# The biases of a self attention's projections as one more matmul per group of columns, in a fused decoder layer on one core

## The chip, the cores and the metric

One Trainium2 chip, one of its cores. The metric is the device time of one execution in microseconds (us): the median of 3 runs.

## The reference, cut to what matters

A decoder layer over x of 8 batches x 128 rows x 256 (f32): self attention with 32 query and 8 key heads of 64, cross attention over a context with 16 heads of 8, and a gated feed-forward part of 1,024 with ternary weights, each behind a layer norm and added to x. What the change touches is the front of the self attention:

```python
q = (x @ Wq.T + bq).reshape(B, S, NUM_HEADS, HEAD_DIM).transpose(0, 2, 1, 3)
k = (x @ Wk.T + bk).reshape(B, S, NUM_KV, HEAD_DIM).transpose(0, 2, 1, 3)
v = (x @ Wv.T + bv).reshape(B, S, NUM_KV, HEAD_DIM).transpose(0, 2, 1, 3)
q = apply_rope(q)    # halves x1, x2 -> x1*cos - x2*sin, x2*cos + x1*sin
k = apply_rope(k)
...
scores = einsum('bkgsd,bktd->bkgst', qg, k) * SCALE * key_weights, causal
a = softmax(scores); o = (a @ v) @ Wo.T + bo
```

Here x is the layer-normed input, the biases are drawn at random (not zero), and the rotation depends on the row.

## The kernel before

One batch after the other goes through four chains of steps: S (self attention), K (the cross attention's keys, queries and row maxima), C (its softmax and output) and F (feed-forward). They are software-pipelined: a turn of the loop works on S of batch i, K of batch i-1, C and F of batch i-2, and Q, the front of S (layer norm, transposed x, the first group of columns, the first rotation) of batch i+1. The loop has 5 turns (i = 2 to 6). Ahead of it run a list FIRST (S of batch 0, Q of batch 1, and the chain W, the preparation of weights and tables) and a list for S of batch 1, K of batch 0 and Q of batch 2; behind it one more for S of batch 7, then END and LAST without S. Each of these lists is an order written out by hand, and every engine runs through the same list, doing in that order those steps in which it has a part (`run`). Engines meet by semaphores alone, so what stands in an engine's queue behind a waiting step waits too.

Groups of columns: the concatenated weights of k, v and q have 3,072 columns, in 6 groups of 512: group 0 is k, 1 is v, 2 to 5 are q. `s_qkv` (L404) computes one group for the 128 rows of a batch: 6 matmuls of 512 columns in f16, since x and the weights are each split into a high and a low f16 part (high x high, high x low, low x high) over two halves of the 256 inputs. The weights are scaled by WS = 64, and 1/64 is taken back in the tables.

What follows a group:
- `s_rope` (VectorE, L684): two multiplications from PSUM, by cos into `rot`, and with swapped halves by sin into `rot_b`. r = 0 is k, r = 1 to 4 are the groups of q. For q the tables `cq`, `sq` hold the scale and the heads' weights as well.
- `s_bias` (GpSimd, L1052 and L1054): adds the bias to `rot_b`, then `rot_b` to `rot`. Since the rotation is done by then, the bias must be rotated as well ("turned"): for each row of the batch and each group, 128 x 512 values in `rowb`.
- `s_high` (ScalarE, L945) and `s_low` (VectorE for k, GpSimd for q, L316): the high and low f16 parts; then TensorE's transposes (L418) and the scores.
- `s_v_out` (VectorE, L672): the values, PSUM times 1/64 plus bias.

The turned biases are made once, in FIRST: `w_turn` (VectorE, L825 to L829), two multiplications, an addition and a scaling for each of five groups. The raw biases come by a DMA that repeats a row of 3,488 numbers on all 128 partitions. The same list prepares the weights: `w_high_w` (ScalarE, L922) and `w_low_w` (VectorE, L835) split a group of w_qkv, `w_tables` (L849) makes the tables, `w_masks` (L856 to L861) the masks, `high_o` and `low_o` (L927, L841) split w_o, `w_sums` and `w_ternary` (L932, L879, L881) make the ternary weights.

Of the kernel before, what the change touches and what calls it, by code (L numbers as in the profile page):

```python
# [6 lines left out]
F32 = mybir.dt.float32  # L7
F16 = mybir.dt.float16
# [7 lines left out]
P = 128  # L16
# [6 lines left out]
T = D  # L23
# [15 lines left out]
for _n, _w in (("ident", P), ("causal", P), ("cos", HD), ("sin", HD), ("xk_cos", T), ("xk_sin", T),  # L39
               ("xq_cos", T), ("xq_sin", T), ("kcol", 1), ("selsum", P)):  # L40
    C32[_n] = (_at, _at + _w)
    _at += _w
# [7 lines left out]
R_KW, R_K = 0, NH  # L50
R_V = R_K + NKV * HD
R_BO = R_V + NKV * HD
R_Q = R_BO + D
R_XBV = R_Q + NH * HD
# [5 lines left out]
    qkv_ps=6, rope_mul=10, biased=5, roped=5, hi=5, lo=5, kswap=1, v_sb=1,  # L60
# [56 lines left out]
S.transpose_x S.ln_stats S.bias0 S.bias1 S.ln_apply S.low_xn S.qkv0 W.high_w0 W.low_w0 W.turn0 S.rope0 S.high0  # L117
W.tables W.high_w1 W.low_w1 W.high_w2 S.low0 S.low1 S.qkv1 S.qkv2 S.keep_x W.low_w2 W.turn1 S.rope1 W.high_w3
S.transpose0 S.transpose1 S.v_out W.low_w3 W.turn2 W.high_w4 S.rope2 S.bias2 W.low_w4 S.bias3 W.turn3 W.high_w5 S.qkv3
S.rope3 S.high1 S.high2 S.transpose2 W.low_w5 S.high3 S.qkv4 S.qkv5 S.scores0 W.masks S.low2 W.turn4 S.low3 S.rope4  # L120
# [38 lines left out]
def build(nc, x, ctx, mask_n, mask_t, w_qkv, w_o, rows, cols, xw, xwo, w_up, w_gate, w_down, c32, c16, out):  # L159
    with ExitStack() as st:  # L160
# [9 lines left out]
        rowb = sb("rowb", [P, WROW])  # L170
        colb = sb("colb", [P, 5])
# [7 lines left out]
        sq = sb("sq", [P, NH, HD])  # L179
        stage = ffw[:].rearrange("p w n -> p (w n)").rearrange("p (c n) -> p c n", c=NCH)  # L180
# [79 lines left out]
        def scores_bank(b, h):  # L260
# [11 lines left out]
        tabs, turned, ones_set, zeroed, nbs, ffsum, totals, scales, terns, pool_set, flagged = (  # L272
            sem(n) for n in ("tabs", "turned", "ones_set", "zeroed", "nbs", "ffsum", "totals", "scales", "terns", "pool_set", "flagged"))
# [95 lines left out]
        def _(pe):  # L369
# [278 lines left out]
        def _(dve):  # L648
# [165 lines left out]
            def w_turn(_, r):  # L814

                at = R_K if r == 0 else R_Q + 512 * (r - 1)
                if r == 0:
                    dve.wait_ge(d_first, 32)
                    dve.wait_ge(d_row1, 16)
                    a, b = (t[:].rearrange("p g t -> p (g t)").bitcast(F32) for t in (qaug, kst))  # L820
                else:
                    dve.wait_ge(d_row, 32)
                    a, b = kz[:, r - 1].rearrange("p j t -> p (j t)").bitcast(F32), oT[:, (r - 1) // 2, 2 * ((r - 1) % 2):2 * ((r - 1) % 2) + 2].rearrange("p n j s -> p (n j s)").bitcast(F32)
                for to, x, by in factors(r, rowb[:, at:at + 512], a, b):
                    v.tensor_tensor(to, x, by, ALU.mult).then_inc(turned, 1)  # L825
# [17 lines left out]
            def w_tables(_, n):  # L843
                dve.wait_ge(d_first, 32)
                dve.wait_ge(d_row1, 16)
# [31 lines left out]
            def w_ternary(_, n):  # L877
# [17 lines left out]
                W=dict(low_w=w_low_w, low_o=w_low_o, tables=w_tables, turn=w_turn, masks=w_masks, scales=w_scales, ternary=w_ternary))  # L895
# [9 lines left out]
        def _(act):  # L905
            a = nc.scalar
            act.dma_start(rowb[:, 0:R_Q], rows[:, 0:R_Q].to_broadcast([P, R_Q])).then_inc(d_row1, 16)
            act.dma_start(k16[:, 0:2 * P], c16[:, 0:2 * P]).then_inc(d_first, 16)
            act.dma_start(rowb[:, R_Q:], rows[:, R_Q:].to_broadcast([P, WROW - R_Q])).then_inc(d_row, 16)
# [97 lines left out]
            def f_high(b, n):  # L1007
# [8 lines left out]
                W=dict(high_w=w_high_w, high_o=w_high_o, sums=w_sums))  # L1016
# [7 lines left out]
        def _(pool):  # L1024
            g_ = nc.gpsimd
            g_.memset(mt[:], 0.0).then_inc(zeroed, 1)
# [12 lines left out]
            def s_keep_x(b, _):  # L1039

                pool.wait_ge(x_in, b * 16 + 16)
                pool.wait_ge(d_row1, 16)
                wait(pool, "x1", b, 0)
                g_.tensor_tensor(xres[:], x_sb[:], rowb[:, R_BO:R_BO + D], ALU.add).then_inc(sg["xres"], 1)

            def s_bias(b, r):

                wait(pool, "rope_mul", b, 2 * r + 2)
                if type(b) is int and b == 0:
                    pool.wait_ge(turned, 4 * r + 4)  # L1050
                at = R_K if r == 0 else R_Q + 512 * (r - 1)
                g_.tensor_tensor(rot_b[:, r % 2, :], rot_b[:, r % 2, :], rowb[:, at:at + 512], ALU.add).then_inc(sg["biased"], 1)  # L1052
                wait(pool, "biased", b, r + 1)
# [32 lines left out]
            pool.wait_ge(turned, 20)  # L1086
# [5 lines left out]
def constants():  # L1092
# [25 lines left out]
    put("xq_sin", sinx * scale)  # L1118
    row = np.arange(P)
# [55 lines left out]
```

## Time and profile before

| | before |
|---|---|
| runs (us) | 664.88, 670.73, 671.13 |
| median (us) | 670.73 |
| the profiled execution's span (us) | 663.2 |
| busy: TensorE / VectorE / ScalarE / GpSimd | 84% / 71% / 56% / 40% |
| granted TensorE clock, mean | 0.956 |
| batch 1's first own group of columns starts (us) | 104.8 |
| the loop's first turn starts (us) | about 156 |
| one turn of the loop (us) | 67.7 |

PE is TensorE's matmuls, PEld its loads of weights, DVE is VectorE, ACT is ScalarE, POOL is GpSimd, SP is SyncE; L404 is line 404 of the kernel. A chain of waits is followed back from the last instruction to what released it. "x12" stands for 12 instructions merged into a row. A matmul's duration is modelled to the end of its pipeline; matmuls overlap, so the distance between starts says what each costs.

### The profile page before, as it was taken

The page shows a single profiled execution, that of the slowest core. Times are in us where ns is not written, and L with a number is a line of the kernel's source. Part 1 is how long each engine was busy: PE and PEld are TensorE (multiplying, and loading weights), DVE is VectorE, ACT ScalarE, POOL GpSimd, SP SyncE. Part 2 cuts the span into 40 slices and gives each one's busy share as a digit, 9 for nine tenths or more (in the row PEclk, how much of TensorE's full clock was granted, in tenths as well). Part 3 has the DMA queues.
Part 4 walks back from the last instruction along what each step waited for, and adds up shares of the span by engine and source line. Part 5 has one row for each costly group of instructions (what it writes and reads, how often), then busy time and mean ns, then how long its engine had stood idle before and what let it go on. Part 6 is the DMA issues. An engine that isn't in the chain of part 4 may idle for free.

```text
span 663.2 us, 13070 instructions
## 1 busy us (share of the span) xinstructions
PE 557.4 (84%) x4066; PEld 340.6 (51%) x4066; DVE 469.2 (71%) x1298; ACT 371.4 (56%) x991; POOL 268.3 (40%) x256
## 2 busy tenths in 40 slices
PE   1344765689999999999999999999999999886874
PEld 0113442455467545764676457645774476434434
DVE  3798685588479857985699569956995688459233
ACT  1236941693679357935794578457854785442422
POOL 1367263733743374236523653255334631001010
PEclk9965897799999999999999999999999999999997
DMA  8332300000000000000000000000000000000000
GB/s 315 141 134 86 113 1 8 1 10 10 2 9 3 17 0 5 3 16 0 0 8 8 8 0 8 8 8 0 8 8 2 1 10 10 1 2 2 9 1 9
DMA packets 6667, 16.38 MB, mean 25 GB/s; under 512 B 865, under 2 KB 4193, under 8 KB 5857
## 3 DMA queue, kind: packets, MB, share of 16 engines
q1 hardware_dynamic: 5184, 11.73, 5.0%
q10 hardware_dynamic: 1440, 4.08, 1.7%
q8 instruction: 27, 0.44, 0.3%
q14 instruction: 16, 0.12, 0.1%
HBM read 14.77 MB, written 1.05 MB: 24 GB/s over the span
## 4 chain that ended last, share of the span: by engine, by line
PE 54%; DVE 14%; POOL 13%; issue 12%; ACT 5%; DMA 1%; POOLq 0%; SPq 0%; DVEq 0%; ACTq 0%
PE PS L584 8%; PE PS L450 7%; PE PS L404 7%; PE PS L438 4%; PE PS L617 4%; POOL rot_b L1052 4%; DVE xnm L760 3%; POOL qs L316 3%; PE PS L532 3%; POOL rot L1054 3%; PE PS L569 3%; PE PS L461 3%; POOL ffw L1077 2%; PE PS L430 2%; PE PS L625 2%
## 5 line engine op out<-in xcount | busy, mean ns | idle before, releaser
L992 ACT ACTIVATE ffw<-PS 128x512 f32<-128x512 f32 x128 | 73.4, 596 | 93.4 <-PE PS L584 50.9
L778 DVE RECIPROCAL ffw<-PS 128x256 f32<-128x256 f32 x32 | 56.2, 1758 | 97.7 <-PE PS L591 97.6
L1067 POOL TENSOR_TENSOR ex<-ex,rinv 128x512 f32<-128x512 f32 x64 | 66.2, 1039 | 130.8 <-DVE rinv L708 130.8
L584 PE MATMUL PS<-ffw,vaug 128*32 128x256 f32 x512 | 105.7, 385 | 0.9 <-ACT ffw L992 0.9
L404 PE MATMUL PS<-wqkv,xnT 128*128 128x512 f16 x288 | 77.5, 416 | 33.7 <-DVE wqkv L835 24.7
L960 ACT ACTIVATE ex<-sm,nmax 128x128 f32<-128x128 f32 x256 | 99.8, 399 | 0.3 <-DVE nmax L702 0.2
L760 DVE TENSOR_REDUCE xnm<-PS 128x2 f32<-128x512 f32 x128 | 82.7, 682 | 5.6 <-PE PS L532 5.4
L1052 POOL TENSOR_TENSOR rot_b<-rot_b,rowb 128x512 f32<-128x512 f32 x40 | 55.5, 1387 | 54.1 <-DVE rot_b L684 53.8
L404 PEld LDWEIGHTS PS<-wqkv,xnT 128*128 128x128 f16 x288 | 28.0, 104 | 71.3 <-issue 35.0
L702 DVE CUSTOM_DVE_ANT_0 sm<-PS,k 128x128 f32<-128x128 f32 x256 | 57.9, 285 | 7.1 <-PE PS L430 5.8
L1077 POOL TENSOR_TENSOR ffw<-ffw 128x256 f32<-128x256 f32 x32 | 23.3, 728 | 94.8 <-DVE ffw L778 94.8
L584 PEld LDWEIGHTS PS<-ffw,vaug 128*32 128x32 f32 x512 | 38.2, 109 | 44.6 <-issue 11.9
L1054 POOL TENSOR_TENSOR rot<-rot,rot_b 128x512 f32<-128x512 f32 x40 | 55.8, 1394 | 3.1
L450 PE MATMUL PS<-pT,v_sb 128*64 128x512 f32 x128 | 55.2, 618 | 0.0
L967 ACT COPY pT<-PS 128x512 f32<-128x512 f32 x64 | 37.2, 581 | 30.9 <-PE PS L438 17.3
L960 ACT ACTIVATION_READ_ACCUMULATOR ex<-sm,nmax 128x1 f32 x256 | 50.3, 196 | 0.0
L569 PE MATMUL PS<-qaug,kz 128*128 128x256 f16 x256 | 44.1, 276 | 5.5 <-issue 1.5
L316 POOL TENSOR_TENSOR qs<-rot,qs 128x512 f16<-128x512 f32 x32 | 38.8, 1213 | 23.5 <-ACT qs L945 23.4
L461 PE MATMUL PS<-wo,oT 128*128 128x256 f16 x384 | 45.9, 273 | 1.1 <-DVE oT L720 0.7
L438 PE MATMUL PS<-k,ex 128*128 128x128 f32 x256 | 41.1, 285 | 4.3 <-POOL ex L1067 2.5
L532 PE MATMUL PS<-kz,qst 128*128 128x256 f16 x256 | 39.3, 274 | 6.0 <-DVE xnm L760 3.0
L430 PE MATMUL PS<-kT,qT 128*128 128x128 f16 x512 | 40.2, 227 | 3.8 <-ACT qT L951 3.1
(125 smaller groups left out, 994.6 us busy)
## 6 DMA issues: line engine op xcount, KB each, us to landing
ffw<-in_w_qkv SPq DMA_DIRECT2D x6, 512.0 KB, 12.7
ffw<-in_w_o SPq DMA_DIRECT2D x2, 1024.0 KB, 6.1
rowb<-in_rows ACTq DMA_DIRECT2D x1, 1088.0 KB, 9.6
x_sb<-in_x SPq DMA_DIRECT2D x8, 128.0 KB, 2.0
ffw<-in_w_down SPq DMA_DIRECT2D x1, 1024.0 KB, 4.8
ffw<-in_w_up SPq DMA_DIRECT2D x1, 1024.0 KB, 4.7
ffw<-in_w_gate SPq DMA_DIRECT2D x1, 1024.0 KB, 4.9
ctx_sb<-in_ctx SPq DMA_DIRECT2D x8, 128.0 KB, 2.1
```

Of the source, the lines that this page charges most:

```text
L404: last = mm(QB[n % 3], xnT[:, a, k, :], wqkv[:, w, n, k, :], start=((k, a, w) == parts[0]), stop=((k, a, w) == parts[-1]))
L438: last = nc.tensor.transpose(A[2][:, j * P:(j + 1) * P], ex[:, g % 2, j, :], ident)
L450: mm(A[3][HD * e:HD * e + HD, :], v_sb[:, g * HD:(g + 1) * HD], pT[:, g % 2, :], start=True, stop=True).then_inc(sg["pv"], 1)
L461: last = mm(A[1][:, 0:D], oT[:, a, n, j, :], wo[:, w, n, j, :], start=(n == 0 and j == 0 and m == 0), stop=(n == NPAIR - 1 and j == GRP - ...
L569: last = mm(dst, k, qaug[:, h // XJ, :], start=True, stop=True)
L584: last = mm(Bk[hg % 2][32 * j:32 * j + 32, 0:T], vaug[:, m, h, :], xpT[:, h % 2, m, :], start=(m == 0), stop=(m == TB - 1))
L760: v.tensor_reduce(xnm[:, h // XJ, h % XJ, :], scores_bank(b, h).rearrange("p (m t) -> p m t", m=TB), AX.X, ALU.min).then_inc(sg["xmax"], 1)
L960: a.activation(ex[:, g % 2, j, :], sm[:, g % 2, j, :], ACT.Exp, bias=nmax[:, h:h + 1], scale=-1.0, accum_out=ssum[:, h:h + 1]).then_inc(sg ...
L992: a.activation(ffw[:, 0, 512 * (h % 2):512 * (h % 2) + 512], Bk[2 + h % 2], ACT.Exp, scale=-1.0).then_inc(sg["xexp"], 1)
L1052: g_.tensor_tensor(rot_b[:, r % 2, :], rot_b[:, r % 2, :], rowb[:, at:at + 512], ALU.add).then_inc(sg["biased"], 1)
L1054: g_.tensor_tensor(rot[:, r % 2, :], rot[:, r % 2, :], rot_b[:, r % 2, :], ALU.add).then_inc(sg["roped"], 1)
L1067: g_.tensor_tensor(ex[:, g % 2], ex[:, g % 2], r, ALU.mult).then_inc(sg["normed"], 1)
```

## The change

The bias is added ahead of the rotation, by TensorE: each group gets a seventh matmul, whose stationary operand `ones16` is 128 x 128 ones and whose moving operand `brow` holds in row 0 the high f16 part of 64 x bias, in row 1 the low part, and zeros in the other 126 rows. So the 10 additions and multiplications that follow lose their bias: GpSimd's addition at L1052 goes (L1054 stays), `s_v_out` only scales, and the whole of `w_turn` goes.

What is new once, at the start: two memsets on GpSimd (`brow`, 128 x 3,072 f16, and `ones16`); a DMA of the 3,072 biases to two partitions (`b32`, in a place that the ternary weights use later); on ScalarE `w_bias_hi`, first in the list, which writes -64 x bias, rounded to f16, to row 0 and 64 x bias to row 1; and on VectorE `w_bias`, behind `ln_apply` and ahead of `low_xn`, which turns that into the high part in row 0 and the remainder in row 1. TensorE waits for `w_bias` between a group's sixth and seventh matmul. The repeated row in `rowb` shrinks from 3,488 to 416 numbers, `w_tables` and `keep_x` wait for it, and `w_sums` waits for `w_bias` too.

```diff
 FIRST
-S.transpose_x S.ln_stats S.bias0 S.bias1 S.ln_apply S.low_xn S.qkv0 W.high_w0 W.low_w0 W.turn0 S.rope0 S.high0
+W.bias_hi S.transpose_x S.ln_stats S.bias0 S.bias1 S.ln_apply W.bias S.low_xn S.qkv0 W.high_w0 W.low_w0 S.rope0 S.high0
...
                 for k, a, w in parts:
-                    last = mm(QB[n % 3], xnT[:, a, k, :], wqkv[:, w, n, k, :], start=((k, a, w) == parts[0]), stop=((k, a, w) == parts[-1]))
-                last.then_inc(sg["qkv_ps"], 1)
+                    mm(QB[n % 3], xnT[:, a, k, :], wqkv[:, w, n, k, :], start=((k, a, w) == parts[0]), stop=False)
+                pe.wait_ge(brow_set, 1)
+                mm(QB[n % 3], ones16[:], brow[:, n * 512:(n + 1) * 512], start=False, stop=True).then_inc(sg["qkv_ps"], 1)
...
-                v.scalar_tensor_tensor(out=v_sb[:], in0=QB[1], scalar=1.0 / WS, in1=rowb[:, R_V:R_V + 512],
-                                       op0=ALU.mult, op1=ALU.add).then_inc(sg["v_sb"], 1)
+                v.tensor_scalar(v_sb[:], QB[1], 1.0 / WS, None, ALU.mult).then_inc(sg["v_sb"], 1)
...
-            def w_turn(_, r):
...
+            def w_bias(_, n):
+
+                dve.wait_ge(brow_hi, 1)
+                v.scalar_tensor_tensor(out=brow[0:2, :], in0=b32, scalar=c("bsel")[0:2, 1:2], in1=brow[0:2, :],
+                                       op0=ALU.mult, op1=ALU.subtract).then_inc(brow_set, 1)
...
-            act.dma_start(rowb[:, 0:R_Q], rows[:, 0:R_Q].to_broadcast([P, R_Q])).then_inc(d_row1, 16)
+            act.dma_start(b32, brows.to_broadcast([2, NQKV])).then_inc(d_row1, 16)
             act.dma_start(k16[:, 0:2 * P], c16[:, 0:2 * P]).then_inc(d_first, 16)
-            act.dma_start(rowb[:, R_Q:], rows[:, R_Q:].to_broadcast([P, WROW - R_Q])).then_inc(d_row, 16)
+            act.dma_start(rowb[:], rows.to_broadcast([P, WROW])).then_inc(d_row, 16)
...
+            def w_bias_hi(_, n):
+
+                act.wait_ge(d_row1, 16)
+                act.wait_ge(d_first, 32)
+                act.wait_ge(brow_zero, 2)
+                a.activation(brow[0:2, :], b32, ACT.Identity, scale=c("bsel")[0:2, 0:1]).then_inc(brow_hi, 1)
...
+            g_.memset(brow[:], 0.0).then_inc(brow_zero, 1)
+            g_.memset(ones16[:], 1.0).then_inc(brow_zero, 1)
...
                 wait(pool, "rope_mul", b, 2 * r + 2)
-                if type(b) is int and b == 0:
-                    pool.wait_ge(turned, 4 * r + 4)
-                at = R_K if r == 0 else R_Q + 512 * (r - 1)
-                g_.tensor_tensor(rot_b[:, r % 2, :], rot_b[:, r % 2, :], rowb[:, at:at + 512], ALU.add).then_inc(sg["biased"], 1)
-                wait(pool, "biased", b, r + 1)
                 g_.tensor_tensor(rot[:, r % 2, :], rot[:, r % 2, :], rot_b[:, r % 2, :], ALU.add).then_inc(sg["roped"], 1)
...
-            pool.wait_ge(turned, 20)
             g_.memset(kz[:], 0.0).then_inc(zeroed, 1)
```

The other steps of the lists keep their places; the five `W.turn` steps are taken out of FIRST.

## Rows read from the trace of the kernel before

**Rows 1.** The page: busy time by engine, and the chain that ended last.

```profile
PE 557.4 (84%) x4066; PEld 340.6 (51%) x4066; DVE 469.2 (71%) x1298; ACT 371.4 (56%) x991; POOL 268.3 (40%) x256
...
PE 54%; DVE 14%; POOL 13%; issue 12%; ACT 5%; DMA 1%; POOLq 0%; SPq 0%; DVEq 0%; ACTq 0%
```

**Rows 2.** Windows by stage: stretch, length, busy time of each engine (instructions).

```profile
core 0: us, PE busy (x) PEld busy (x) DVE busy (x) ACT busy (x) POOL busy (x), PEclk, DMA share, GB/s
0.00:104.80 104.80, 47.40 (x257) 25.33 (x258) 78.30 (x154) 45.27 (x105) 48.03 (x36) 0.83 0.34 125
104.80:156.00 51.20, 40.26 (x278) 25.17 (x279) 33.62 (x122) 29.19 (x91) 26.91 (x26) 0.91 0.02 7
295.50:363.20 67.70, 65.91 (x509) 41.34 (x510) 51.66 (x157) 44.07 (x122) 31.36 (x32) 1.00 0.02 6
498.60:566.30 67.70, 64.64 (x504) 41.05 (x502) 48.58 (x149) 43.59 (x121) 28.21 (x28) 1.00 0.02 6
```

**Rows 3.** TensorE's waits in one turn: who for whom, us, times, longest.

```profile
PE PS L596 <- POOL ffw L1077: 1.0, 1, 1.0
```

**Rows 4.** Chain of waits (start, us, what), head and loop; last, L404's matmul durations.

```profile
27.55 5.21 PE PS L404 x12
...
295.48 2.71 PE PS L404 x12
...
L404 PE MATMUL PS<-wqkv,xnT x288: 376/379/634, 13.9 to 515.0; 128*128 128x512 f16 x144
```

**Rows 5.** Timeline of ScalarE in the head: start, us, instruction, idle before and releaser.

```profile
6.25 1.28 ACT L937 ACT_TABLE_LOAD   x1 [6.25 <-issue]
...
11.47 1.06 ACT L922 ACTIVATE wqkv<-ffw 128x1024 f16<-128x1024 f32 x1 [1.95 <-DMA ffw<-in_w_qkv]
...
70.78 1.92 ACT L932 ACTIVATE tern<-ffw 128x2048 f16<-128x2048 f32 x1
```

**Rows 6.** Timeline of VectorE in the head.

```profile
9.55 0.42 DVE L677 TENSOR_TENSOR xnT<-PS,xnT 128x256 f16<-128x256 f32 x1 [1.25 <-ACT xnT L937]
...
16.68 0.69 DVE L684 TENSOR_TENSOR rot<-PS,k 128x512 f32<-128x512 f32 x1 [0.51 <-PE PS L404]
...
17.89 2.28 DVE L849 SCALAR_TENSOR_TENSOR cq<-k,rowb 128x2048 f32<-128x2048 f32 x1
20.09 3.35 DVE L849 SCALAR_TENSOR_TENSOR sq<-k,rowb 128x2048 f32<-128x2048 f32 x1
...
36.42 1.75 DVE L825 TENSOR_TENSOR kz<-rowb,cq 128x512 f32<-128x512 f32 x1
...
41.12 0.68 DVE L684 TENSOR_TENSOR rot<-PS,cq 128x512 f32<-128x512 f32 x1
...
50.30 1.49 DVE L856 TENSOR_SCALAR nbn<-qst 128x512 f16<-128x512 int32 x1
...
54.46 0.69 DVE L861 TENSOR_REDUCE small<-nbn 128x1 f32<-128x512 f16 x1
...
57.76 0.68 DVE L684 TENSOR_TENSOR rot<-PS,cq 128x512 f32<-128x512 f32 x1
...
67.89 2.29 DVE L841 SCALAR_TENSOR_TENSOR wo<-ffw,wo 128x2048 f16<-128x2048 f32 x1
```

**Rows 7.** Timeline of GpSimd: bias additions in the head and the first of batch 1.

```profile
18.05 3.24 POOL L1052 TENSOR_TENSOR rot_b<-rot_b,rowb 128x512 f32<-128x512 f32 x1 [10.20 <-DVE rot_b L684]
...
59.12 1.26 POOL L1052 TENSOR_TENSOR rot_b<-rot_b,rowb 128x512 f32<-128x512 f32 x1 [3.61 <-DVE rot_b L684]
...
90.87 2.25 POOL L1052 TENSOR_TENSOR rot_b<-rot_b,rowb 128x512 f32<-128x512 f32 x1
...
110.51 1.27 POOL L1052 TENSOR_TENSOR rot_b<-rot_b,rowb 128x512 f32<-128x512 f32 x1 [5.69 <-DVE rot_b L684]
```

**Rows 8.** Timeline of TensorE: last transposes of batch 0, batch 1's groups, its last transposes.

```profile
64.94 1.03 PE L418 MATMUL PS<-k,qs 128*128 128x128 f16 x8 [6.58 <-POOL qs L316]
...
104.78 5.43 PE L404 MATMUL PS<-wqkv,xnT 128*128 128x512 f16 x18 [7.37 <-DVE tern L881]
...
127.03 1.01 PE L418 MATMUL PS<-k,qs 128*128 128x128 f16 x8 [1.19 <-ACT qT L951]
```

More of the change, by code:

```diff
@@ L38 @@
 _at = 0
-for _n, _w in (("ident", P), ("causal", P), ("cos", HD), ("sin", HD), ("xk_cos", T), ("xk_sin", T),
+for _n, _w in (("ident", P), ("causal", P), ("cos", HD), ("sin", HD), ("bsel", 2), ("xk_cos", T), ("xk_sin", T),
                ("xq_cos", T), ("xq_sin", T), ("kcol", 1), ("selsum", P)):
@@ L49 @@
 NQKV = (NH + 2 * NKV) * HD
[L50 to L54, printed above, removed]
+R_KW, R_BO = 0, NH
+R_XBV = R_BO + D
 WROW = R_XBV + P
@@ L116 @@
 FIRST = [parsed(word) for word in """
-S.transpose_x S.ln_stats S.bias0 S.bias1 S.ln_apply S.low_xn S.qkv0 W.high_w0 W.low_w0 W.turn0 S.rope0 S.high0
-W.tables W.high_w1 W.low_w1 W.high_w2 S.low0 S.low1 S.qkv1 S.qkv2 S.keep_x W.low_w2 W.turn1 S.rope1 W.high_w3
-S.transpose0 S.transpose1 S.v_out W.low_w3 W.turn2 W.high_w4 S.rope2 S.bias2 W.low_w4 S.bias3 W.turn3 W.high_w5 S.qkv3
-S.rope3 S.high1 S.high2 S.transpose2 W.low_w5 S.high3 S.qkv4 S.qkv5 S.scores0 W.masks S.low2 W.turn4 S.low3 S.rope4
+W.bias_hi S.transpose_x S.ln_stats S.bias0 S.bias1 S.ln_apply W.bias S.low_xn S.qkv0 W.high_w0 W.low_w0 S.rope0 S.high0
+W.tables W.high_w1 W.low_w1 W.high_w2 S.low0 S.low1 S.qkv1 S.qkv2 S.keep_x W.low_w2 S.rope1 W.high_w3
+S.transpose0 S.transpose1 S.v_out W.low_w3 W.high_w4 S.rope2 S.bias2 W.low_w4 S.bias3 W.high_w5 S.qkv3
+S.rope3 S.high1 S.high2 S.transpose2 W.low_w5 S.high3 S.qkv4 S.qkv5 S.scores0 W.masks S.low2 S.low3 S.rope4
 S.mask0 S.mask1 S.bias4 W.high_o0 S.transpose3 W.low_o0 W.high_o1 S.transpose4 S.exp0 S.scores1 S.high4 S.exp1
@@ L156, with build @@
 """.split()]
-def build(nc, x, ctx, mask_n, mask_t, w_qkv, w_o, rows, cols, xw, xwo, w_up, w_gate, w_down, c32, c16, out):
+def build(nc, x, ctx, mask_n, mask_t, w_qkv, w_o, rows, brows, cols, xw, xwo, w_up, w_gate, w_down, c32, c16, out):
     with ExitStack() as st:
@@ L170, in build @@
         rowb = sb("rowb", [P, WROW])
+        brow = sb("brow", [P, NQKV], F16)
+        ones16 = sb("ones16", [P, P], F16)
         colb = sb("colb", [P, 5])
@@ L179, in build @@
         sq = sb("sq", [P, NH, HD])
+        b32 = tern[:].rearrange("p w n -> p (w n)").bitcast(F32)[0:2, :]
         stage = ffw[:].rearrange("p w n -> p (w n)").rearrange("p (c n) -> p c n", c=NCH)
@@ L271, in build @@
         d_ffw = [sem(f"d_ffw{n}") for n in range(3)]
-        tabs, turned, ones_set, zeroed, nbs, ffsum, totals, scales, terns, pool_set, flagged = (
-            sem(n) for n in ("tabs", "turned", "ones_set", "zeroed", "nbs", "ffsum", "totals", "scales", "terns", "pool_set", "flagged"))
+        tabs, brow_zero, brow_hi, brow_set, ones_set, zeroed, nbs, ffsum, totals, scales, terns, pool_set, flagged = (
+            sem(n) for n in ("tabs", "brow_zero", "brow_hi", "brow_set", "ones_set", "zeroed", "nbs", "ffsum", "totals", "scales", "terns", "pool_set", "flagged"))
         passed = sem("passed")
@@ L844, in w_tables @@
                 dve.wait_ge(d_first, 32)
-                dve.wait_ge(d_row1, 16)
+                dve.wait_ge(d_row, 32)
                 kw = rowb[:, R_KW:R_KW + NH].rearrange("p (h o) -> p h o", o=1).to_broadcast([P, NH, HD])
@@ L894, in _ @@
                        low=f_low, out=f_out),
-                W=dict(low_w=w_low_w, low_o=w_low_o, tables=w_tables, turn=w_turn, masks=w_masks, scales=w_scales, ternary=w_ternary))
+                W=dict(low_w=w_low_w, low_o=w_low_o, tables=w_tables, bias=w_bias, masks=w_masks, scales=w_scales, ternary=w_ternary))
             run(steps, FIRST, S=0, W=0, Q=1)
@@ L1015, in _ @@
                 F=dict(transpose_x=f_transpose_x, tanh=f_tanh, high=f_high),
-                W=dict(high_w=w_high_w, high_o=w_high_o, sums=w_sums))
+                W=dict(bias_hi=w_bias_hi, high_w=w_high_w, high_o=w_high_o, sums=w_sums))
             run(steps, FIRST, S=0, W=0, Q=1)
@@ L1041, in s_keep_x @@
                 pool.wait_ge(x_in, b * 16 + 16)
-                pool.wait_ge(d_row1, 16)
+                pool.wait_ge(d_row, 32)
                 wait(pool, "x1", b, 0)
@@ L1118, in constants @@
     put("xq_sin", sinx * scale)
+    put("bsel", np.array([[-WS, 0.0], [WS, WS]] + [[0.0, 0.0]] * (P - 2), f))
     row = np.arange(P)
@@ L1158 @@
         w_o=a["L0_attn_Wo"].T.reshape(NPAIR, 2, GRP, HD, D).transpose(1, 3, 0, 2, 4).reshape(P, 2, NPAIR // 2 * GRP * D),
-        rows=np.concatenate([a["L0_attn_key_weights"], a["L0_attn_bk"], a["L0_attn_bv"], a["L0_attn_bo"], a["L0_attn_bq"],
-                             a["L0_xattn_bv"]])[None],
+        rows=np.concatenate([a["L0_attn_key_weights"], a["L0_attn_bo"], a["L0_xattn_bv"]])[None],
+        brows=np.concatenate([a["L0_attn_bk"], a["L0_attn_bv"], a["L0_attn_bq"]])[None],
         cols=np.stack([xbq, xbq[perm], xbk, xbk[perm], a["L0_xattn_bo"]], 1),
```

17 lines of the change are left out of this document (2 added, 15 removed).

## The prediction

> **What bounds the kernel now.** I read the page first. TensorE is busy for 84% of the span and holds 54% of the chain that ended last; VectorE holds 14%, GpSimd 13% [rows 1]. An average like this hides stages, so the second view is the windows by stage [rows 2]. Up to 104.8 us (the head: batch 0 together with the weight preparation) TensorE is busy for only 47.4 of 104.8 us and VectorE for 78.3: the head is a chain through VectorE, GpSimd and ScalarE. From 104.8 to 156 us (batch 1 enters) TensorE is busy for 40.3 of 51.2. From there on it is full: one turn of the loop lasts 67.7 us and TensorE works 65.9 of them; in the stretch in which batch 7 is the self attention's last, 64.6 of 67.7. The third view is TensorE's waits inside one turn, which are headed by 1.0 us for GpSimd's L1077 [rows 3]; the busy time leaves 0.8 us for all others. L1077 is the scaling of the cross attention's output, which follows a reciprocal on VectorE, not the bias additions. So a turn of the loop is set by TensorE's own work, and no addition at L1052 is waited for there.
>
> **The loop: what is added.** Each group of 512 columns gets a seventh matmul, 128x512 in f16. The added one has the shape of its neighbours, with another stationary operand to load. In the chain, 12 such matmuls lie 2.71 us long (226 ns each) where TensorE is warm, and 12 lie 5.21 us long (434 ns) in the head [rows 4]. I take 217 ns for a warm one (between the 226 and the 213 ns that 512 columns take at the higher clock level, 2.4 GHz, which the loop is granted throughout [rows 2]); its bounds are nothing (if it slipped into a wait) and 434 ns. The loads of weights lie under the matmuls already. All six groups of a batch stand in dense stretches, none ahead of the one wait of 1.0 us, and that wait follows TensorE's own sums, so it moves along with them. The loop runs 5 turns (batches 2 to 6) with 6 groups each, and batch 7's stretch has 5 more: 35 x 0.217 = 7.6 us more. What goes in these stretches (the L1052 addition of 1.27 us, five times a batch, on GpSimd with 31.4 us busy of 67.7 [rows 2]) is hidden and gives nothing. The value path's addition becomes a scaling of the same 512 values read from PSUM; I cost that at no change, as VectorE has 16 us of idle time in a turn [rows 2].
>
> **The very start: what is added.** ScalarE ends its table load at 7.5 us [rows 5], and the first thing in its order is now the conversion of 3,072 biases on two partitions. 1,024 elements take it 1.06 us and 2,048 take 1.92 [rows 5], so 3,072 take 2.8: to 10.3. The copy of the transposed x and the first weight's high part follow, by 11.7, where the latter ended at 12.5 before [rows 5]. VectorE then makes the low row. The same operation takes it 2.29 us for 2,048 elements [rows 6], so some 3.4 for 3,072: 10.4 to 13.8. Behind it on VectorE wait xnT's low part (0.42 us [rows 6]) and the first weight's low part (1,024 elements, so 1.2), to 15.3. TensorE then needs 7 cold matmuls, 3.2 us with the drain. So rope0 starts at 18.6 and not at 16.68 [rows 6]: 1.9 us lost. The two new memsets stand first on GpSimd, which had waited idle for the first variance, and ScalarE needs them only at 7.5 us: nothing. The biases' loads shrink, which brings x and the weights in earlier, but the bias chain above ends later than they do: nothing either.
>
> **The head: what is removed.** The five turnings of the bias (four VectorE operations each; turning 2 takes from 36.42 to rope2 at 41.12, 4.7 us [rows 6]) and one of two GpSimd operations of each rotation. I walked the head on with the order as it is written:
> - GpSimd's addition at 18.05 takes 3.24 us while VectorE works on the tables [rows 7]; alone it takes 1.27. One addition less pays for the 1.9 us: the tables (2.28 and 3.35 us [rows 6]) start at 19.8 and end at 25.4, low_w1 starts there and not at 26.3, and groups 1 and 2 start at 26.7 and not at 27.55 [rows 4]. They have two cold matmuls more (0.87), so rope1 starts at 32.8, as before. Gain so far: 0.
> - low_w3 stays as it is; group 3 ends at 39.6 with its seventh matmul and turning 2 is gone: rope2 at 39.6 for 41.12 [rows 6], 1.5 us. Turning 3 goes too: group 4 ends at 45.1, rope3 starts at 45.2, gain 2.8. The masks' preparation (50.30 to the end of L861's reduction, 4.8 us [rows 6]) then runs from 47.5 to 52.3, and with turning 4 gone rope4 starts there for 57.76 [rows 6]: 5.5 us. The last bias addition before the queries' last transposes (1.26 us at 59.12 [rows 7]) goes as well, but ScalarE, which must first do the weights and the exponentials, gives some of it back. The last transposes start at about 59.7 for 64.94 [rows 8]: gain 5.3 (bounds 3.5 and 6.5).
> - From there to 90 us the same chain of exponentials, with nothing changed in it, is moved by 5.3. Then batch 1's first addition (2.25 us at 90.87 [rows 7]) goes ahead of the keys, their swap and the third ternary weight; part is lost because kz's memset moves up against the swap. I take 1.7 us: batch 1's matmuls start at 97.8 for 104.78 [rows 8], gain 7.0 in all.
> - From 104.8 on batch 1's rotations queue on GpSimd, and four additions of 1.27 us go there (the first of them in [rows 7]), 5.1 us. The low part of r=3 would be ready 4.4 us earlier; but ScalarE's copies and exponentials are next, and TensorE has a few more matmuls ahead of them: the transposes at 127.03 [rows 8] come 3.5 us earlier. Gain 10.5 us by 156.
>
> The Trainium skill (SBUF — State Buffer, section Who interferes with whom) says that a VectorE instruction with two SBUF inputs holds up a GpSimd instruction that reads SBUF, and the reverse. The 3.24 us of [rows 7] beside the tables, against 1.26, agree. By that each removed turning also speeds up GpSimd; where it bears, my walk has it.
>
> **The sum.** 7.6 - 10.5 = -2.9 us on the profiled 663.2, so 660.3. The three runs shown are 664.88, 670.73 and 671.13; the profiled execution lies 1.1% under their median, and I carry the ratio over: 670.73 x 660.3 / 663.2 = 667.8 us.
>
> **The rivals.**
> 1. The head gives back more: the removed pieces count in full. Turnings 2 to 4 at up to 4.7 us each are 14.1, and the additions on the path 3.24 + 1.26 + 2.25 + 4 x 1.27 = 11.8 [rows 6, 7], so at most 25.9 - 1.9 = 24 us; with the loop's 7.6 that is -16.4: 646.8 in the profile, 654 as median. For it: the head is latency-bound, nearly everything in it queues. Against it: the masks, ScalarE's in-order work and the cold TensorE come next within 1 to 2 us. It is over 1% from a head gain of 14.3 us on.
> 2. Slower: the seventh matmul costs more than its columns. It stands behind a wait of its own (for the bias rows) in the middle of a group and reads another stationary operand. If TensorE let its pipe run dry there, each would cost its whole duration (a modelled 376 ns at least [rows 4]) and an exposed load of weights (81 ns, 41.34 us for 510 loads [rows 2]), 0.46 us: 35 x 0.46 = 16.0, less 10.5 gives +5.5: 668.7, as median 676. It decides against the change from 0.30 us a piece on (10.5 / 35), and is over 1% (6.7 us) slower from 0.49. Against it: the groups before are parted by waits too and lie against each other without a gap.
> 3. Nothing is left of the gain: ScalarE's queue (weights, copies, exponentials) absorbs the head's gain down to some 5 us. 7.6 - 5 = +2.6: 665.8, as median 673. For it: ScalarE already holds 2 us or so of what GpSimd's gain would be in my walk. Against it: rope4 is 5.5 us earlier on VectorE alone.
> 4. The seventh matmul costs half of its columns' time, because it overlaps with its neighbours or slips into small waits: 35 x 0.108 = 3.8, less 10.5 is -6.7, 656.5 and as median 664.0. It would need matmuls that lie closer than the 226 ns of [rows 4]; nothing in the trace has that. The Trainium skill (TensorE: Matmul & The Clock Gate, section Back-to-back issue gap) would have it so: it gives some 131 ns for such a matmul in a sustained stream of loads and matmuls, by which the loop's price would be an estimated 4.6 us.
>
> **How the numbers follow.** Forecast 0.48, rival 1 0.24, rival 2 0.08, rival 3 0.16, rival 4 0.04. The forecast's own range, head gain 7 to 14 us, is 664 to 671. For 8 in 10 I take 658 (a head gain of 20 us) to 675. About 1% is what a measurement of this kernel can tell from no change. Faster by over 1% (under 664): rival 1 and the lower edge of the forecast and of rival 4, 0.28. Slower by over 1%: rival 2 and a bit of rival 3, 0.10. Within 1%: 0.62.
>
> **What would show it.** The loop's turn should be 69.0 us for 67.7 (6 x 0.217 more); 67.7 would say that the matmuls are hidden, 70.4 that rival 2 holds. Batch 1's groups should start near 98 us and the loop near 146 for 156. rope0 should start at 18.6. If rope4 comes well before 52 us or batch 1's groups before 93, rival 1 holds; if they come after 101, rival 3. TensorE's waits in the loop should still be one of 1.0 us behind L1077's counterpart and next to nothing else.

## The result, and the profile after

Four runs of each kernel on one chip: after 682.66 us median (681.81 to 684.95), before 670.2 us (664.88 to 671.13). The ratio over all the runs is 1.0225, 95% interval 1.0186 to 1.0263: the change makes the kernel about 2.2% slower (the two medians alone give 1.019). Executions of before lie between 664.8 and 671.1 us, the longer ones at lower granted clocks (0.941 to 0.951, the shortest at 0.956 and 0.961), so its median differs from one measurement to the next and every ratio below is to the runs of before made beside it. The profiled execution has a span of 680.4 us, where before has 663.2: 17.2 us more.

The page of after, with what answers to [rows 1] (busy times, the shares of the chain) and the packets on the queue that fetches instructions:

```profile
PE 574.2 (84%) x4114; PEld 345.9 (51%) x4114; DVE 453.2 (67%) x1279; ACT 373.6 (55%) x992; POOL 214.0 (31%) x218
...
q8 instruction: 63, 1.03, 0.6%
...
PE 58%; issue 17%; DVE 12%; POOL 6%; ACT 6%; ACTq 1%; POOLq 0%; DVEq 0%
```

"Issue", time in which an engine waited for nothing that the profile shows, holds 17% of the chain instead of 12%. The same line of queue 8 on the page of before:

```profile
q8 instruction: 27, 0.44, 0.3%
```

The head got shorter, as the change meant it to. VectorE's timeline of after answers to [rows 6], its first row is `w_bias`:

```profile
10.79 3.40 DVE L817 SCALAR_TENSOR_TENSOR brow<-tern,k,brow 2x3072 f16<-2x3072 f32 x1 [4.04 <-ACT brow L923]
...
18.98 0.69 DVE L684 TENSOR_TENSOR rot<-PS,k 128x512 f32<-128x512 f32 x1 [3.33 <-PE PS L406]
...
33.24 0.69 DVE L684 TENSOR_TENSOR rot<-PS,cq 128x512 f32<-128x512 f32 x1 [4.04 <-PE PS L406]
...
40.17 0.69 DVE L684 TENSOR_TENSOR rot<-PS,cq 128x512 f32<-128x512 f32 x1 [3.21 <-PE PS L406]
...
45.40 0.69 DVE L684 TENSOR_TENSOR rot<-PS,cq 128x512 f32<-128x512 f32 x1 [2.81 <-PE PS L406]
...
52.40 0.68 DVE L684 TENSOR_TENSOR rot<-PS,cq 128x512 f32<-128x512 f32 x1
```

TensorE's timeline of after, the counterpart of [rows 8] (last transposes of batch 0, first own group of batch 1, last transposes of batch 1 and the first scores behind them):

```profile
59.91 0.82 PE L419 MATMUL PS<-k,qs 128*128 128x128 f16 x6 [4.85 <-POOL qs L316]
...
97.18 2.72 PE L404 MATMUL PS<-wqkv,xnT 128*128 128x512 f16 x6 [4.80 <-issue]
...
116.53 0.62 PE L419 MATMUL PS<-k,qs 128*128 128x128 f16 x8 [2.22 <-POOL qs L316]
116.99 0.61 PE L431 MATMUL PS<-kT,qT 128*128 128x128 f16 x8
```

The same scores in before:

```profile
127.83 1.06 PE L430 MATMUL PS<-kT,qT 128*128 128x128 f16 x8
```

The gain in the head is there. To see where more than that went, one needs a mark in every turn. The eight small matmuls of the cross attention (`PS<-k,mt`) stand once in each, right at its end. TensorE's timeline of before, the first, second and sixth mark (a turn of the loop lies between one mark and the next) and the one that ends batch 7's stretch:

```profile
159.49 0.62 PE L548 MATMUL PS<-k,mt 128*128 128x128 f16 x8 [0.21 <-DVE mt L766]
...
227.10 0.62 PE L548 MATMUL PS<-k,mt 128*128 128x128 f16 x8 [0.22 <-DVE mt L766]
...
498.01 0.62 PE L548 MATMUL PS<-k,mt 128*128 128x128 f16 x8 [0.22 <-DVE mt L766]
...
565.25 0.62 PE L548 MATMUL PS<-k,mt 128*128 128x128 f16 x8 [0.22 <-DVE mt L766]
```

The windows of after from mark to mark (stretch, length, busy time of each engine, granted clock, DMA): five turns, batch 7's stretch, and the rest.

```profile
147.26:216.16 68.90, 67.09 (x515) 42.01 (x515) 51.72 (x157) 44.06 (x122) 25.13 (x26) 1.00 0.03 8
216.16:290.36 74.20, 68.91 (x515) 42.45 (x515) 51.69 (x157) 44.05 (x122) 25.12 (x26) 0.98 0.03 7
290.36:362.71 72.35, 67.25 (x514) 42.00 (x514) 51.70 (x157) 44.07 (x122) 25.13 (x26) 1.00 0.02 7
362.71:436.57 73.86, 68.93 (x514) 42.45 (x514) 51.70 (x157) 44.05 (x122) 25.13 (x26) 0.98 0.03 7
436.57:511.80 75.23, 69.83 (x514) 42.63 (x515) 51.71 (x157) 44.06 (x122) 25.14 (x26) 0.95 0.02 7
511.80:580.10 68.30, 65.37 (x505) 41.13 (x506) 49.05 (x150) 43.19 (x120) 23.40 (x24) 1.00 0.02 6
580.10:680.40 100.30, 76.01 (x464) 41.55 (x464) 46.56 (x86) 32.56 (x64) 8.01 (x12) 0.90 0.01 4
```

The first turn lasts 68.9 us, 1.3 more than before's, as much as six more matmuls were forecast to cost. Turns two to five last 72.4 to 75.2 us. Batch 7's stretch, nearly the same work written out behind the loop, is back at 68.3. What parts the slow turns from the two others is that they are entered by a jump back. TensorE's timeline of after at those places:

```profile
216.16 0.62 PE L549 MATMUL PS<-k,mt 128*128 128x128 f16 x8 [0.21 <-DVE mt L766]
...
220.25 2.23 PE L404 MATMUL PS<-wqkv,xnT 128*128 128x512 f16 x6 [3.48 <-issue]
...
290.36 0.62 PE L549 MATMUL PS<-k,mt 128*128 128x128 f16 x8 [0.21 <-DVE mt L766]
294.28 1.46 PE L404 MATMUL PS<-wqkv,xnT 128*128 128x512 f16 x6 [3.30 <-issue]
...
440.79 2.72 PE L404 MATMUL PS<-wqkv,xnT 128*128 128x512 f16 x6 [3.59 <-issue]
```

At the first matmul of a turn TensorE stands idle for 3.1 to 3.6 us, four times (3.48, 3.30, 3.13, 3.59: 13.5 us in all), and waits for no semaphore. Behind three of the stops (3.48, 3.13 and 3.59 us of idle) the granted clock falls for a while, behind the one of 3.30 it does not: behind the fourth, six matmuls last 2.72 us, at 1.2 GHz, where they last 1.46 at 2.4 GHz. The busy time of these three turns is 68.9, 68.9 and 69.8 us for 67.2, some 6 us in all.

The books, against before: up to the loop's first mark 147.26 - 159.49 = -12.2; five turns 364.5 - 338.5 = +26.0, of which 6.5 are matmuls, 13.5 stops and 6.0 the clock; batch 7's stretch 68.3 - 67.2 = +1.1; the rest 100.3 - 98.0 = +2.3 (at a granted clock of 0.90 for 0.93). Sum +17.2.

The trace of queue 8 points to the cause. Its packets in the loop's later turns, by the DMA view of before from 232 to 500 us, and of after from 220 to 490:

```profile
q8 instruction: 1, 0.02, 0.0%
```

```profile
q8 instruction: 32, 0.52, 0.8%
```

Each packet is 16,384 bytes (1.03 MB in 63). The one packet of before lies behind the loop: between its marks at 227.1 and 498.0 there is none. So before fetches its loop once and then runs it from what TensorE holds, while after fetches it anew in each of turns two to five, 9 packets a time; 4 x 9 = 36 is the whole difference between 63 and 27. The two part in the first turn already, ahead of any jump. From the first mark to the second, before and after:

```profile
q8 instruction: 6, 0.10, 0.6%
```

```profile
q8 instruction: 7, 0.11, 0.8%
```

The Trainium skill (Runtime: NRT & Kernel Launch, section Instruction fetch mechanics) says that TensorE's instruction memory holds 128 KiB, or 2,048 instructions, refilled in blocks of 16 KiB (256 instructions), and that a taken branch to a target outside the current window of two such blocks waits for a fetch. The packets' size and the stops of after at its jumps agree with it; before's jump back, over more than six blocks, has no stop. The same section says that this memory is no cache from which a loop gains and that fetching is hidden by the pace of the instructions; the trace of before, with no packet in 271 us of loop, and the stops of after contradict both here, and the measurement decides.

### The profile page after: what moved, and what is told of

The parts are those of the page before. It is cut to its first block, busy times and chain, and to the rows that moved or that the text cites. A ratio compares the mean times of both kernels' runs of the same rounds, so it can differ in the third digit from the quotient of the medians.

```text
span 680.4 us, 13103 instructions
## 1 busy us (share of the span) xinstructions
PE 574.2 (84%) x4114; PEld 345.9 (51%) x4114; DVE 453.2 (67%) x1279; ACT 373.6 (55%) x992; POOL 214.0 (31%) x218
## 3 DMA queue, kind: packets, MB, share of 16 engines
q8 instruction: 63, 1.03, 0.6%
## 4 chain that ended last, share of the span: by engine, by line
PE 58%; issue 17%; DVE 12%; POOL 6%; ACT 6%; ACTq 1%; POOLq 0%; DVEq 0%
PE PS L404 9%; PE PS L585 8%; PE PS L451 7%; PE PS L618 4%; PE PS L439 4%; DVE xnm L760 3%; PE PS L533 3%; PE PS L462 3%; PE PS L570 3%; PE PS L626 3%; PE PS L431 2%; POOL ffw L1071 2%; ACT ex L957 2%; PE PS L597 2%; POOL rot L1048 2%
## 5 line engine op out<-in xcount | busy, mean ns | idle before, releaser
L404 PE MATMUL PS<-wqkv,xnT 128*128 128x512 f16 x288 | 84.6, 438 | 42.4 <-DVE wqkv L824 22.5
L404 PEld LDWEIGHTS PS<-wqkv,xnT 128*128 128x128 f16 x288 | 29.2, 108 | 83.7 <-issue 53.9
L684 DVE TENSOR_TENSOR rot<-PS,cq 128x512 f32<-128x512 f32 x32 | 21.7, 680 | 53.8 <-PE PS L406 53.5
L316 POOL TENSOR_TENSOR qs<-rot,qs 128x512 f16<-128x512 f32 x32 | 37.4, 1168 | 44.6 <-ACT qs L942 44.4
L439 PE MATMUL PS<-k,ex 128*128 128x128 f32 x256 | 40.2, 280 | 4.8 <-POOL ex L1061 3.0
```

Of the source, the lines that this page charges most:

```text
L439: last = nc.tensor.transpose(A[2][:, j * P:(j + 1) * P], ex[:, g % 2, j, :], ident)
```

## The experiments

In the built program I counted TensorE's instructions, each load of weights and each matmul for itself. The loop's body has 1,689 before and 1,701 after (two more for each of 6 groups), and it starts later in after, since 13 groups stand ahead of it (26 instructions). In blocks of 256 it runs from 5.81 to 12.40 before and from 5.91 to 12.55 after. (Position 5.81 is instruction 1,486 of TensorE's program.) So two explanations are at hand: the body's length, or its place. An untaken branch ahead of the loop moves it without a change to what the loop executes. Two of the waits written in it come to one instruction of the built program, so 384 waits are 192 instructions, 0.75 of a block.

**The loop of after, moved.**

```diff
             hidden["any"] = pe.value_load(flag[0:1, 0:1])
+            with pe.If(hidden["any"]):
+                for _ in range(384):
+                    pe.wait_ge(terns, 3)
             rounds(pe, steps)
```

> The changed kernel plus 192 TensorE instructions that are never executed (they stand in a branch that is not taken, ahead of the loop), so that the loop's code lies 192 instructions, 0.75 of a fetched block, later. What the trace of the changed kernel shows: in every turn some 9 blocks of 16 KB of TensorE's code are fetched, and at the jump back TensorE stands still for 3.1 to 3.6 us, four times, after which the clock is low for a while; the kernel before fetches nothing in its turns 2 to 5. Theory (position): whether the loop stays in TensorE's instruction memory depends on how many 16 KB blocks it touches, and that on where its code starts; with the pad it touches one fewer. Then no fetch after the first turn, turn 69.0 us, whole span about 661 (19.5 us less), ratio to the kernel before 0.997. Rival (length): the body of 1,701 instructions for 1,689 is too long wherever it lies: span about 680 as without the pad. Rival (price of the matmul): the seventh matmul costs more than its columns: no change by a pad either.

Measured: 660.65 us against 665.52 for before, ratio 0.9914 (0.9882 to 0.9946), 22 us less than the kernel after. The page's queue 8 and TensorE's timeline at the jump into the third turn:

```profile
q8 instruction: 28, 0.46, 0.3%
```

```profile
284.22 0.62 PE L549 MATMUL PS<-k,mt 128*128 128x128 f16 x8 [0.22 <-DVE mt L769]
284.81 1.46 PE L404 MATMUL PS<-wqkv,xnT 128*128 128x512 f16 x6
286.10 0.38 PE L406 MATMUL PS<-brow,ones 128*128 128x512 f16 x1
286.32 1.46 PE L404 MATMUL PS<-wqkv,xnT 128*128 128x512 f16 x6
```

The stop is gone, all five turns last 68.9 to 69.1 us, and the instructions that run in them are those of after. The loop's loss lay in where the code lies. The seventh matmul follows the sixth without a gap: from 284.81 to 286.32 a group of seven takes 1.51 us, 216 ns for each.

**The loop of before, moved** by 128 waits (start 6.06) and by 384 (start 6.56), with the same edit:

> The kernel before, not changed but for 64 TensorE instructions that are never executed, ahead of the loop: its loop's code starts 64 instructions later (the change itself moved it by 26). Theory (position): the unchanged loop now touches one block more and is fetched again in each turn: 4 stalls of 3.1 to 3.6 us and the low clock behind them, span 663 + 15 to 20, about 680, ratio 1.02 to 1.03. Rival (length), rival (price of the matmul): span 663, ratio 1.00.

> The kernel before with 192 such instructions that are never executed. Control of the pad itself: by the position theory the loop starts early in a block again and stays resident: span 663, ratio 1.00. If dead code ahead of the loop costs time by itself, this one is slower as well, and more than the one with 64.

Measured: 689.95 us, ratio 1.036 (1.0314 to 1.0406), and 691.11 us, ratio 1.0351 (1.0316 to 1.0386). The kernel before, with nothing of the change in it, loses 3.5% by the move alone. The first lost more than the 2 to 3% that I expected: its turns two to five take 22.4 us more than before's, 5.6 a jump. The second was a miss: I had expected a control without loss. The page and timeline of the second:

```profile
q8 instruction: 63, 1.03, 0.6%
```

```profile
300.23 0.62 PE L548 MATMUL PS<-k,mt 128*128 128x128 f16 x8 [0.22 <-DVE mt L769]
304.12 5.28 PE L404 MATMUL PS<-wqkv,xnT 128*128 128x512 f16 x12 [3.27 <-issue]
```

What follows: the place matters for both bodies, and the 384 waits that cure after spoil before. The boundaries of the blocks are therefore not where my count has whole numbers.

**The loop of after, moved by half of that** (192 waits, start 6.29), a single run:

> The changed kernel with 96 instructions never executed ahead of the loop: by the position theory the loop still starts in the later part of a block (at 0.74 to 0.88 of it) and touches the larger number of blocks: span about 680, fetches in every turn. If any shift at all cured it, this would be at 661 as well.

Measured: 679.14 us, a span of 677.4, 63 packets: no gain, as expected of the place.

By now all runs but one fit blocks whose boundaries lie at some 0.6 of my count (5.6, 6.6 and so on; between 0.56 and 0.66), and a loop that stays if it touches 7 of them and is fetched anew if it touches 8. The one is after itself: it touches 7 and is fetched anew. The rule was made up from these runs, so it needs a test of its own. To set this against length and against the place of the start alone, I shortened the body by one of three matmuls in a branch that is never taken here (128 instructions), and set 128 waits ahead of the loop in after, 512 in before.

```diff
-                mm(dst, bigi[:, 1, :], pairs, start=False, stop=False)
...
+            with pe.If(hidden["any"]):
+                for _ in range(128):
+                    pe.wait_ge(terns, 3)
```

> The kernel after, in which one of three matmuls in a branch for masked keys (never taken with this mask, so nothing of the result changes) is left out; that makes the loop's body 128 TensorE instructions shorter (1,573 for 1,701, counted in the built program). Ahead of the loop stands an untaken branch of 128 instructions, so that the loop starts where it does in the kernel after (5.91 blocks of 256 instructions) and ends half a block earlier (12.06 for 12.55). Theory of resident code (the loop's blocks stay in TensorE's instruction memory if they are few enough: 7 or so counted with the alignment): the loop stays resident, turns of 69.0 us, about 27 packets on the instruction queue for 63, no idle time at the loop's first matmul, 657 to 662 us. Rival (the start of the loop inside its block decides, whatever its end): as the kernel after, 63 packets, turns of 72 to 75 us, 680 us. Either way each TensorE instruction that runs is that of the kernel after.

> The kernel before with the same part of the branch left out (never taken, so the result is unchanged) and its loop moved back by an untaken branch, so that it starts at 6.56 blocks of 256 instructions and ends at 12.66: a body of 1,561 instructions, 128 fewer than that of the kernel before, but over one boundary more by the boundaries that the earlier runs suggest (between 0.56 and 0.66 of my count). Theory of blocks with fixed boundaries: not resident, 63 or so packets on the instruction queue (a few fewer, since the body is shorter), turns of 71 to 75 us, 685 to 692 us. Rival (the body's length alone decides, with some threshold that the length of before also meets): 27 packets, turns of 67.7, 663 to 670 us.

Measured: the short after, which starts at 5.91 as after does, 661.33 us, ratio 0.9903 (0.9871 to 0.9935), 25 packets. The short and late before 691.41 us, ratio 1.0365 (1.0312 to 1.0419), 62 packets. TensorE's waits of the first over one turn, headed by the cross attention's scaling as in [rows 3], and then of the second over three:

```profile
PE PS L596 <- POOL ffw L1073: 1.0, 1, 1.0
```

```profile
PE PS L404 <- issue: 10.2, 3, 3.6
```

Both came out as the rule had it. The shortest body of all, 1,561 instructions, is fetched anew in each turn, and one of 1,701 is not; and of two loops that start at 5.91, the short one stays and after's does not. So neither the length alone nor the start alone decides. All places together:

| kernel | body | start | end | blocks, with boundaries at 0.6 | packets | us, or ratio |
|---|---|---|---|---|---|---|
| before | 1,689 | 5.81 | 12.40 | 7 | 27 | 1 |
| after | 1,701 | 5.91 | 12.55 | 7, to the end of the 7th | 63 | 1.0225 |
| after, 384 waits | 1,701 | 6.66 | 13.31 | 7 | 28 | 0.9914 |
| after, 192 waits | 1,701 | 6.29 | 12.93 | 8 | 63 | 679.14 us |
| before, 128 waits | 1,689 | 6.06 | 12.66 | 8 | 63 | 1.036 |
| before, 384 waits | 1,689 | 6.56 | 13.16 | 8 | 63 | 1.0351 |
| after, short | 1,573 | 5.91 | 12.06 | 7 | 25 | 0.9903 |
| before, short, late | 1,561 | 6.56 | 12.66 | 8 | 62 | 1.0365 |

After itself ends so close to a boundary (some 0.05 of a block, a dozen instructions) that the next block is asked for before the jump, and the packets show it: 7 land in its first turn, the last of them between 214.0 and 214.5 us, ahead of the stop at 216.8. The same number parts all the kernels of this document. Each one whose loop stays gets 6 packets between the first mark and the second, and each one whose loop is fetched anew gets 7. Why that one block more costs the loop its place, and how near to a boundary an end may lie, stays open: the margin rests on this kernel alone, with boundaries known to a tenth of a block.

**The seventh matmul left out**, so that TensorE's code is that of before:

```diff
-                    mm(QB[n % 3], xnT[:, a, k, :], wqkv[:, w, n, k, :], start=((k, a, w) == parts[0]), stop=False)
-                pe.wait_ge(brow_set, 1)
-                mm(QB[n % 3], ones16[:], brow[:, n * 512:(n + 1) * 512], start=False, stop=True).then_inc(sg["qkv_ps"], 1)
+                    last = mm(QB[n % 3], xnT[:, a, k, :], wqkv[:, w, n, k, :], start=((k, a, w) == parts[0]), stop=((k, a, w) == parts[-1]))
+                last.then_inc(sg["qkv_ps"], 1)
```

> The changed kernel without its seventh matmul: the biases of k, q and v are left out of the result, all else is done, and TensorE's code is that of the kernel before, so its loop is not moved. By the account so far (loop turn 67.7 us without the matmul and 69.0 with it; head 12.7 us shorter with it, some 2 of cold matmuls in the head and batch 1 held back): turn 67.7, the loop starts near 145, span 648 to 650, ratio 0.975 to 0.98. The matmuls' price is then the difference to the padded changed kernel (span 657.5), 8 to 9 us. Rival: TensorE is not what bounds the loop, and the matmul's price is hidden: span 656 or more.

Measured: 650.63 us, ratio 0.9732 (0.967 to 0.9794), 27 packets. A turn by TensorE's windows:

```profile
211.24:279.04 67.80, 65.98 (x509) 41.37 (x509) 51.69 (x157) 44.07 (x122) 25.16 (x26) 1.00 0.02 6
```

Against the moved after (turns of 69.0) a turn is 1.28 us shorter, 213 ns a matmul, and from the first to the last mark 405.8 us stand against 413.3: 7.55 us for 35 matmuls, 216 ns each. The first mark is at 143.6 for 146.3 (147.3 in after), so the matmuls cost the head 2.7 us or a little more. The medians differ by 10.0 us, and 7.55 + 2.7 is 10.2, but the two profiled spans differ by 6.8 only: the rest behind batch 7 takes this kernel 101.3 us at a granted clock of 0.88, and the moved after 97.9 at 0.93.

```profile
549.39:650.70 101.31, 76.20 (x464) 41.09 (x464) 46.46 (x86) 32.56 (x64) 8.02 (x12) 0.88 0.01 4
```

Nothing is fetched anew here, so that rest varies by itself with the clock: from 97.8 to 101.3 us in the kernels whose loop stays. After's 100.3 lies among them, and its +2.3 in the books can't be laid to the fetches.

**The two halves of what is removed, each alone, in before.** First the turnings left out (five `W.turn` steps out of FIRST, the raw bias added), then the addition at L1052 left out with the turnings kept:

```diff
-S.qkv0 W.high_w0 W.low_w0 W.turn0 S.rope0
+S.qkv0 W.high_w0 W.low_w0 S.rope0
```

```diff
-                g_.tensor_tensor(rot_b[:, r % 2, :], rot_b[:, r % 2, :], rowb[:, at:at + 512], ALU.add).then_inc(sg["biased"], 1)
-                wait(pool, "biased", b, r + 1)
```

> The kernel before without the five turnings on VectorE (GpSimd adds the raw biases, so the result is not the reference's); TensorE's code and its place are unchanged. Turnings' share of the head: 4 to 6 us, rope4 near 53 for 57.8, loop turn 67.7, span 657 to 659. Rival (VectorE's turnings lie in the shadow of the cold matmuls and the masks): under 2 us, span over 661.

> The kernel before with its turnings but without GpSimd's addition at L1052 (the biases of q and k are left out); TensorE's code and its place are unchanged. The additions' share: 6 to 9 us, nearly all of it ahead of 127 us (batch 0's first rotation, batch 1's), and nothing in the loop: turn 67.7 us; span 654 to 657. Rival (the additions cost time in the loop too, by queueing on GpSimd): turn below 67.2, span under 652.

Measured: without turnings 657.35 us, ratio 0.9846 (0.9769 to 0.9923), the first mark 8.3 us earlier (151.16 for 159.49). Without additions 653.0 us, ratio 0.978 (0.9705 to 0.9856), the first mark 14.2 us earlier (145.25). In both the turns stay at 67.7 us: in the loop the additions are hidden, as [rows 3] said. Both pieces are worth more than I expected of them: rope4 comes at 48.93 without the turnings (53 expected), and the span of 651.1 without the additions lies where I had put the rival, though the rival's shorter turn did not come. The turnings bring all of it early, 8.8 us at batch 0's last transposes and no more behind them. The additions bring 7.4 us by there, 10.0 by batch 1's groups, 13.6 by batch 1's last transposes and 14.2 at the mark. They are not additive: with both gone and the bias chain of `w_bias` ahead of them (the kernel without the seventh matmul) the mark comes 15.9 us earlier, not 22.5. Without the additions VectorE gets to rope0 at 16.66 and to rope1 at 29.18, without the turnings at 16.48 and 32.05:

```profile
16.66 0.69 DVE L684 TENSOR_TENSOR rot<-PS,k 128x512 f32<-128x512 f32 x1 [0.51 <-PE PS L404]
29.18 0.68 DVE L684 TENSOR_TENSOR rot<-PS,cq 128x512 f32<-128x512 f32 x1
```

**A version that keeps the gain and leaves the loop alone.** Batches 0 and 1 take their bias by the matmul; batches 2 to 7 take it by turned rows and GpSimd's addition, which the loop hides. The turnings are put where VectorE is idle, two of them behind FIRST; kz's memset goes to VectorE, and an untaken branch of 432 waits holds the loop at a good place (start 6.75, end 13.35). `early(b)` is true for batches 0 and 1.

```diff
-                    mm(QB[n % 3], xnT[:, a, k, :], wqkv[:, w, n, k, :], start=((k, a, w) == parts[0]), stop=False)
+                    last = mm(QB[n % 3], xnT[:, a, k, :], wqkv[:, w, n, k, :], start=((k, a, w) == parts[0]), stop=((k, a, w) == parts[-1] and not early(b)))
+                if early(b):
+                    pe.wait_ge(brow_set, 1)
+                    last = mm(QB[n % 3], ones16, brow[:, n * 512:(n + 1) * 512], start=False, stop=True)
+                last.then_inc(sg["qkv_ps"], 1)
```

> A version meant to beat both: batches 0 and 1 take their biases by the seventh matmul, as the change has it (the head has idle time on TensorE), batches 2 to 7 by GpSimd's addition of turned rows as before (the loop has idle time on GpSimd and none on TensorE). The five turnings lie where VectorE waits: one each after the first, third and fifth weight part, two after the third ternary weight. TensorE's loop has the old body of 1,689 instructions, and dead instructions ahead of it put its start at 0.75 of a block, where it stays resident. Expected: loop turn 67.7 us, loop start 12 us earlier than before less up to 3 for the turnings, span 651 to 654, ratio 0.98 to 0.985. Rival (the turnings in those gaps cost what they cost before): span 655 to 658. Rival (place of the code): if 0.75 were no resident place for this body, span 670 or more.

Measured: 654.04 us, ratio 0.9798 (0.9739 to 0.9856), 27 packets, the loop's mark at 145.2:

```profile
212.82:280.54 67.72, 65.93 (x508) 41.35 (x508) 51.68 (x157) 44.07 (x122) 31.42 (x31) 1.00 0.02 6
```

It computes all that the reference asks. By the ratio it is 2.0% faster than before (1.7% by the two medians), and 4.2% faster than after (654.04 / 682.66).

## Why the prediction was wrong

Forecast was 667.8 us in a range of 658 to 675; the result is 682.66, above the range, on the side to which I had given 0.10.

- **The step that failed** is "The loop: what is added". It priced the 35 matmuls and nothing else: 7.6 us. The change also adds code, 26 instructions ahead of the loop and 12 in it, and these move the loop's end against a boundary of TensorE's instruction blocks. With the loop moved by 384 waits the stops are gone. They cost 13.5 us, and the lower clock behind them 6.0, together 19.5; the forecast span is 660.3 and the measured one 680.4, and the other misses nearly cancel (+2.3 behind batch 7, -1.7 in the head). The sign that I had named for the loop failed with it: apart from the wait of 1.0 us TensorE should have waited for next to nothing there, and it waited 13.5 us at the first group. I had not read the page's line of queue 8 as something that a change can move; 27 packets of 256 instructions are 6,912, fewer than five turns of a body of 1,689 alone would take, so it said that the loop was held.
- **No rival had it.** Rival 2, the only slower one, looked for the loss in the matmul itself (0.46 us each). That is refuted: 0.21 to 0.22 us each, without a gap. The mechanism that struck is not a price per matmul at all: it comes once per jump back, and not in the first turn.
- **The price of a matmul** was right: 217 ns forecast, 213 and 216 measured. (The 226 ns a piece of [rows 4], its upper neighbour, hold the last matmul's modelled end; by starts the 12 lie 212 ns apart.) Rival 4 (half of it) is refuted, and with it the 131 ns that the Trainium skill (TensorE: Matmul & The Clock Gate, section Back-to-back issue gap) gives for a sustained stream: by that a turn would be 0.8 us longer, and it was 1.3.
- **The very start** was right: `w_bias` ends at 14.2 (13.8 forecast), rope0 at 18.98 (18.6).
- **The head, walked on**: rope1 to rope4 at 33.2, 40.2, 45.4 and 52.4 against 32.8, 39.6, 45.2 and 52.3; the last transposes at 59.9 against 59.7; batch 1's groups at 97.2 against 97.8; batch 1's last transposes at 116.5, 10.5 us earlier than before's, as forecast. There the forecast stopped, and the gain at the first mark is 12.2. The 1.7 us in between are a term that I had put at nothing: TensorE's clock. Behind those transposes before runs its first scores at 1.2 GHz (eight matmuls in 1.06 us), after at 2.4 GHz (0.61), with a granted clock of 1.00 for 0.93 up to the mark. What lifted it there is not shown; in the kernels without the seventh matmul that stretch stays longer (31.8 and 32.0 us for 30.7).
- **Rival 1** (head gain of over 14.3) and **rival 3** (5) are both refuted for this change: 12.2 us in after, 13.2 in the moved after.
- **The sum without the stops**: the moved after is 4.9 us under before in the medians, and 657.5 - 663.2 = -5.7 in the spans, where I forecast -2.9. The larger head gain explains it: the moved after comes to its first mark at 146.3 us, 13.2 earlier than before and 2.7 more than forecast, and its loop and batch 7's stretch cost the 7.6 us of the forecast.

## What to carry to other kernels

A loop that an engine holds in its instruction memory is free to fetch, and here whether it was held depended on how many blocks it touched and how near to a boundary it ended, so also on the code ahead of it. When a change adds instructions to a long loop or ahead of it, compare the packets of the instruction queue and the time of the first turn with that of the later ones before judging the change by its total: here the same work took 660.65 or 682.66 us. The two totals alone would call the change a loss of 2.2%; with both loops held it gains 0.9%. And a cost that the loop hides but the head does not can be moved out of the head alone, which with the loop held was worth 2.0%.

## What the runs showed of the hardware that was not expected

- In after, a jump back to code that TensorE no longer holds stops it for 3.1 to 3.6 us. The lower clock behind most of the stops adds to that: turns two to five of after take 295.6 us and those of the moved after 276.1, so 4.9 us a jump, of which 3.4 are the stop. In the kernel before, moved by 128 waits, it is 5.6 us a jump.
- Bodies of 1,701 instructions are held or not by place, as in the table; 7 blocks touched are held (save in after, which ends at the seventh's end) and 8 are not. By the figures of the Trainium skill (Runtime: NRT & Kernel Launch, section Instruction fetch mechanics), 2,048 instructions in blocks of 256, the memory has room for 8, so the runs show one block less of use to a loop.
- The packets of the instruction queue in a loop's first turn, ahead of any jump back, told the two kinds of loop apart in every kernel here: 6 or 7.
- An untaken branch of 128 waits, with which the loop's first mark comes 0.3 us later (159.83 for 159.49), made the tuned kernel before 3.6% slower.
